# Three table stores and a combining gather in a fused graph and mixture kernel: stores in pieces or not waited for in place, gathers that read index columns directly

### What is the reference?

```python
# mixture: each node takes its two best of 16 experts
top_probs, top_idx = jax.lax.top_k(probs, 2)
top_probs = top_probs / jnp.sum(top_probs, axis=-1, keepdims=True)
dispatch = jnp.sum(jax.nn.one_hot(top_idx, n_experts, dtype=x.dtype) * top_probs[..., None], axis=-2)
...
return jnp.einsum('bseo,bse->bso', expert_out, dispatch)

# graph attention, for each of two heads
h = node_feats @ W
s_l = h @ a_l
s_r = h @ a_r
logits = s_l[src] + s_r[dst]
e = jnp.exp(-jax.nn.leaky_relu(logits, negative_slope=ALPHA))
row_sum = jax.ops.segment_sum(e, src, num_segments=N)
h_prime = jax.ops.segment_sum(e[:, None] * h[dst], src, num_segments=N)
return jax.nn.elu(h_prime / row_sum[:, None])

# slice attention, last step
return out_x @ W_out + b_out
```

### Which lines change?

Four things. The store of `node_table` is issued in two pieces and its block doesn't wait; the experts' gathers wait for it. `head_table` is stored two tiles at a time while later tiles are computed, each step in two pieces. The output is stored the same way within the last stage, and the separate block goes. The combining gathers read a column of `slot_i` as their index, take 128 rows (`slot_i` is cleared first, the last three rows are not used), have 16 buffers, and are written out without a loop.

```diff
-def node_table(nc, sem, m, name, y, table):
+def begin_node_table(nc, m):
...
-            sp.dma_start(table.rearrange("(p t) d -> p t d", t=TILES), y[:]).then_inc(stored, 16)
-            sp.wait_ge(stored, 16)
+            for lanes in SPLIT:
+                sp.dma_start(m.node_table.rearrange("(p t) d -> p t d", t=TILES)[lanes], m.y[lanes]).then_inc(m.norm_table_stored, 16)
...
+                pool.wait_ge(m.norm_table_stored, 32)
                 blocks(pool, gather)
...
-        idx = [ctx.enter_context(nc.sbuf_tensor(f"comb_idx{u}", [LANES, 1], I32)) for u in range(4)]
-        got = [ctx.enter_context(nc.sbuf_tensor(f"comb_got{u}", [LANES, DIM], F32)) for u in range(4)]
+        got = [ctx.enter_context(nc.sbuf_tensor(f"comb_got{u}", [P, DIM], F32)) for u in range(BUFS)]
...
-                def gather(u):
-                    own_waits(nc.gpsimd, m)
-                    nc.gpsimd.indirect_dma_start(got[u][:], None, m.routed[:, :],
-                                                 bass.IndirectOffsetOnAxis(ap=idx[u][:, 0:1], axis=0)).then_inc(landed[u], 16)
-
-                with pool.Fori(0, TILES // 2) as i:
-                    for u in range(4):
-                        pool.wait_ge(idx_ready, 4 * i + (u + 1))
-                        gather(u)
+                for n, (k, t) in enumerate(items):
+                    if n >= BUFS:
+                        pool.wait_ge(done, n - BUFS + 1)
+                    pool.indirect_dma_start(got[n % BUFS][:], None, m.routed[:, :],
+                                            bass.IndirectOffsetOnAxis(ap=r.slot_i[:, k, t:t + 1], axis=0)).then_inc(landed[n % BUFS], 16)
...
+                chain.link(nc.vector.memset(r.slot_i[:], 0))
...
-                sp.wait_ge(copied, STEPS)
-                sp.wait_ge(summed, 2 * STEPS)
-                sp.dma_start(m.head_table.rearrange("(p t) d -> p t d", t=TILES), rows[:]).then_inc(stored, 16)
-                sp.wait_ge(stored, 16)
+                for n in range(STEPS):
+                    tiles = slice(n * ST, (n + 1) * ST)
+                    sp.wait_ge(copied, n + 1)
+                    sp.wait_ge(summed, 2 * n + 2)
+                    for lanes in SPLIT:
+                        sp.dma_start(m.head_table.rearrange("(p t) d -> p t d", t=TILES)[lanes, tiles, :], rows[lanes, tiles, :]).then_inc(stored, 16)
+                sp.wait_ge(stored, 32 * STEPS)
...
+                for n in range(turns):
+                    tiles = slice(2 * n, 2 * n + 2)
+                    sp.wait_ge(taken, 2 * n + 2)
+                    for lanes in SPLIT:
+                        sp.dma_start(out.rearrange("(p t) d -> p t d", t=TILES)[lanes, tiles, :], m.x[lanes, tiles, :]).then_inc(stored, 16)
+                sp.wait_ge(stored, 32 * turns)
```

More of the change, by code:

```diff
@@ L120, in __init__ @@
         self.rows_landed = sem("rows_landed")
+        self.norm_table_stored = sem("norm_table_stored")
         self.steps = Chain(nc.vector, sem("vector_steps"))
@@ L929, in _ @@
                 message_low(groups - 1)
-def node_table(nc, sem, m, name, y, table):
-    stored = sem(name + "_stored")
+def begin_node_table(nc, m):
     with nc.Block() as block:
@@ L1188, in __init__ @@
         self.expert = sb("expert", [LANES, TOP, TILES])
-        self.slot_i = sb("slot_i", [LANES, TOP, TILES], I32)
+        self.slot_i = sb("slot_i", [P, TOP, TILES], I32)
         self.node_of_slot = sb("node_of_slot", [P, MOE_BLOCKS], I32)
@@ L1504, in moe_combine @@
 def moe_combine(nc, sem, m, r):
-    idx_ready = sem("comb_idx_ready")
-    landed = [sem(f"comb_landed{u}") for u in range(4)]
+    BUFS = 16
+    items = [(k, t) for t in range(TILES) for k in range(TOP)]
+    landed = [sem(f"comb_landed{u}") for u in range(BUFS)]
     done = sem("comb_done")
     with ExitStack() as ctx:
-        idx = [ctx.enter_context(nc.sbuf_tensor(f"comb_idx{u}", [LANES, 1], I32)) for u in range(4)]
-        got = [ctx.enter_context(nc.sbuf_tensor(f"comb_got{u}", [LANES, DIM], F32)) for u in range(4)]
+        got = [ctx.enter_context(nc.sbuf_tensor(f"comb_got{u}", [P, DIM], F32)) for u in range(BUFS)]
         with nc.Block() as block:
@@ L1527, in _ @@
             @block.vector
             def _(dve):
[L1529 to L1537, removed]
-                                                   ALU.mult, ALU.add).then_inc(done, 1)
@@ L1540, in statistics @@
[L1540 to L1557, removed]
+                for n, (k, t) in enumerate(items):
+                    dve.wait_ge(landed[n % BUFS], 16 * (n // BUFS) + 16)
+                    if k:
+                        dve.wait_ge(done, n)
+                    nc.vector.scalar_tensor_tensor(m.x[:, t, :], got[n % BUFS][0:LANES], r.gate[:, k, t:t + 1], m.x[:, t, :],
+                                                   ALU.mult, ALU.add).then_inc(done, 1)
+                    if k:
+                        dve.wait_ge(done, n + 1)
+                        nc.vector.bn_stats(m.stats[:, t, :], m.x[:, t, :])
@@ L1572, in mixture @@
         layer_norm(nc, sem, m, "ln_b", m.x, m.y, with_stats=False)
-        node_table(nc, sem, m, "norm_table", m.y, m.node_table)
+        begin_node_table(nc, m)
         moe_gates(nc, sem, m, io, r)
@@ L1581, in _ @@
                 chain = m.steps
+                chain.link(nc.vector.memset(r.slot_i[:], 0))
                 for a in range(TOP):
                     chain.link(nc.vector.tensor_scalar(node[:, a * TILES:(a + 1) * TILES], m.node[:], -float(NODE_MID), None, ALU.add))
-                chain.link(nc.vector.scalar_tensor_tensor(r.slot_i[:].rearrange("p a t -> p (a t)"), blk[:], float(P), pos[:], ALU.mult, ALU.add))
+                chain.link(nc.vector.scalar_tensor_tensor(r.slot_i[0:LANES].rearrange("p a t -> p (a t)"), blk[:], float(P), pos[:], ALU.mult, ALU.add))
         def finish(dve, chain, tables):
@@ L1956, in __init__, with slice_attention @@
         self.norm = sb("norm", [P, PAIRS])
-def slice_attention(nc, sem, m, io):
+def slice_attention(nc, sem, m, io, out):
     with ExitStack() as ctx:
@@ L1969, in slice_attention @@
         token_attention(nc, sem, m, io, s)
-        slices_out(nc, sem, m, io, s)
+        slices_out(nc, sem, m, io, s, out)
 def slice_tokens(nc, sem, m, io, s):
@@ L2332, in _, with slices_out @@
                 nc.vector.tensor_copy(s.mixed[:], mo_ps[:]).then_inc(taken, 1)
-def slices_out(nc, sem, m, io, s):
+def slices_out(nc, sem, m, io, s, out):
     staged = sem("so_staged")
@@ L2342, in slices_out @@
     biased = sem("so_biased")
+    stored = sem("out_stored")
     with ExitStack() as ctx:
@@ L2349, in slices_out, with _ @@
         with nc.Block() as block:
+            @block.sync
+            def _(sp):
+                for n in range(turns):
[4 more added lines that the diff above has]
+                sp.wait_ge(stored, 32 * turns)
             @block.tensor
@@ L2435, in gather_and_update @@
         node_mlp(nc, sem, m, io, by_src)
[L2438 to L2445, removed]
 def gnn_moe_gat_slice_kernel(nc, io_gine, io_moe, io_gat, io_slice, out):
@@ L2465, in gnn_moe_gat_slice_kernel @@
         graph_attention(nc, sem, m, io_gat, by_src)
-        slice_attention(nc, sem, m, io_slice)
-        store_output(nc, sem, m, out)
+        slice_attention(nc, sem, m, io_slice, out)
 GINE = ["x", "src", "dst", "edge_attr_256"] + ["L0_gnn_" + n for n in
```

### What did one profiled run look like?

How to read it: one execution, slowest core, us unless ns; L and a number is a source line. 1 busy time by engine, 2 the same in 40 slices (tenths; PEclk the granted TensorE clock), 3 DMA queues, 4 the chain that set the end, 5 groups by cost and what they waited for, 6 DMA issues and landing times. The chain is left out here.

```text
span 2791.5 us, 46568 instructions
## 1 busy us (share of the span) xinstructions
PE 2090.2 (75%) x13095; PEld 1806.7 (65%) x13096; DVE 1650.7 (59%) x4813; ACT 1008.1 (36%) x1931; POOL 1409.8 (51%) x1131
## 2 busy tenths in 40 slices
PE   3599989999999999919349999951366766662966
PEld 2588878888888888819338888851344444441855
DVE  5477776766666666666264444444555555556962
ACT  1244444544544444414115555530122222221311
POOL 1487787877877777720001111125377777770000
PEclk9799999999999999969569999985677667675978
DMA  6566666666666666550037677742233333361000
GB/s 166 137 122 132 128 126 131 133 132 129 133 130 132 131 132 128 113 115 1 38 106 236 237 240 245 245 139 57 70 90 89 90 88 92 90 86 31 1 9 37
DMA packets 186354, 325.62 MB, mean 117 GB/s; under 512 B 30014, under 2 KB 111723, under 8 KB 185298
## 3 DMA queue, kind: packets, MB, share of 16 engines
q0 software_dynamic: 85280, 141.65, 25.5%
q1 hardware_dynamic: 100118, 181.83, 21.0%
q10 hardware_dynamic: 900, 1.50, 0.2%
HBM read 260.52 MB, written 64.30 MB: 116 GB/s over the span
## 5 line engine op out<-in xcount | busy, mean ns | idle before, releaser
L631 POOL DMA_INDIRECT edge_sums<-edge_agg,edge_slot x316 | 553.9, 1753 | 174.8 <-issue 78.0
L1769 POOL DMA_INDIRECT att_got<-head_table,att_idx x352 | 404.5, 1149 | 143.7 <-issue 107.0
L622 POOL DMA_INDIRECT edge_nf<-node_table,edge_node_idx x316 | 325.7, 1031 | 152.4 <-issue 88.1
L750 ACT ACTIVATE edge_whole<-edge_h_ps,edge_b 128x512 f32<-128x512 f32 x316 | 216.5, 685 | 480.5 <-PE edge_h_ps L467 477.0
L465 PE MATMUL edge_e_ps<-edge_w_high,edge_hid_low 128*128 128x256 f32 x1264 | 356.7, 282 | 0.1
L466 PE MATMUL edge_e_ps<-edge_w_low,edge_hid_high 128*128 128x256 f32 x1264 | 355.8, 282 | 0.0
L467 PE MATMUL edge_e_ps<-edge_w_high,edge_hid_high 128*128 128x256 f32 x1264 | 355.4, 281 | 0.0
L1799 PE MATMUL att_s_ps<-att_w,att_hot 128*125 128x258 f32 x704 | 276.8, 561 | 4.6 <-issue 3.5
L465 PE MATMUL edge_h_ps<-edge_eat_high,edge_w_low 128*128 128x512 f32 x632 | 248.9, 394 | 23.6 <-DVE edge_eat_low L810 23.6
L1361 POOL DMA_INDIRECT moe_rows<-node_table,moe_idx x54 | 51.7, 958 | 398.4 <-DVE moe_idx L1472 398.1
L467 PE MATMUL edge_h_ps<-edge_eat_high,edge_w_high 128*128 128x512 f32 x632 | 252.3, 399 | 0.0
(11 more groups left out here) (344 smaller groups left out, 4526.5 us busy)
## 6 DMA issues: line engine op xcount, KB each, us to landing
moe_w<-in_L_ffn_w_dram SPq DMA_DIRECT2D x162, 512.0 KB, 4.7
edge_ea<-in_edge_attr_dram SPq DMA_DIRECT2D x77, 448.0 KB, 5.1
edge_dst_row<-dst_rows SPq DMA_DIRECT2D x79, 256.0 KB, 4.5
routed<-moe_out SPq DMA_DIRECT2D x54, 128.0 KB, 6.2
att_got<-head_table,att_idx POOLq DMA_INDIRECT x352, 2.8
edge_nf<-node_table,edge_node_idx POOLq DMA_INDIRECT x316
edge_sums<-edge_agg,edge_slot POOLq DMA_INDIRECT x316
edge_ea<-in_edge_attr_dram SPq DMA_DIRECT2D x77, 64.0 KB, 5.4
```

Of the source, the lines that this page charges most:

```text
L622: pool.indirect_dma_start(nf[u][:, j, :], None, m.node_table[:, :], bass.IndirectOffsetOnAxis(ap=node_idx[u][:, j:j + 1], axis=0)).then_in ...
L631: pool.indirect_dma_start(m.sums[k][:, :], bass.IndirectOffsetOnAxis(ap=slot[u][:, j:j + 1], axis=0), agg[u][:, j, :], None, compute_op=AL ...
L750: act.activation(whole[c][:], h_ps[:, c % 2, 0:N], ACT.Relu, bias=b1[:, c:c + 1]).then_inc(hid_whole, 1)
L1769: pool.indirect_dma_start(got[v][:, j, :], None, m.head_table[:, :], bass.IndirectOffsetOnAxis(ap=idx[v][:, j:j + 1], axis=0)).then_inc(la ...
```

### How long did it take before?

| what | value |
|---|---|
| median of three runs | 2793.99 us (2787.79 to 2800.44) |
| profiled execution | 2793.28 us |
| its span in the trace | 2791.5 us |
| PE busy | 2090.2 us, 75% |
| DVE busy | 1650.7 us, 59% |
| POOL busy | 1409.8 us, 51% |
| ACT busy | 1008.1 us, 36% |
| highest rate of DMA in one of 40 slices | 245 GB/s |
| `node_table`, `head_table`, `out` stores (one DMA each) | 2500.0, 2519.5, 2500.0 KB |
| combining gathers | 40, from 1862.0 to 1922.8 us, 4.1 us from issue to landing |

### What was predicted before the run?

The prediction took four places where nothing else runs, three stores and the combining gathers, as all on the path: 18 + 18 + 12 + 10 = 58 us, so 2793.99 - 58 gives 2736 us, between 2724 and 2752.

### Faster or slower?

Run time went down by 2.5%.

The changed kernel takes 2723.89 us (median of four runs, 2718.02 to 2725.66) where the kernel before takes 2794.43 us (four runs of its own, 2787.79 to 2800.44). The ratio is 0.9753, with a 95% interval of 0.9733 to 0.9774: 70.5 us less, and between 63 and 75 us by the interval. The profiled execution took 2718.02 us, with a span of 2716.3 us in the trace.

What follows compares the result with a forecast made beforehand.

Steps and rivals of the forecast that it cites:

- the waits named: VectorE waits for combining gathers, which wait for index copies; the gates' first matmul waits for `gate_b`, queued behind the store.
- the four terms: Savings at output store, head table, node table and combining gathers: 18 + 18 + 12 + 10 = 58 us, all on the path.
- Output store: Last stage: the store leaves the path except its last piece, 250 KB in about 3 us; 18 of 21 us go.
- Head table: Head-table stage: two-tile pieces, 258 KB per about 2.4 us (108 GB/s), keep up with the stage; 18 us go.
- Node table: Before the gates: 2.56 MB stored in about 10 us instead of 21; first gate matmul some 11 to 12 us earlier.
- Combining gathers: Combining stage: 128-row gathers come each 1.28 us, no longer waiting for index copies; 40 x 0.24 = 10 us go.
- The way to the other side: Combining stage: written-out gathers reading a strided index column take 2.9 us each, losing 55 us and more; ends near 2801 us.

### Why was the prediction right, and where it was too small?

The forecast was 2736 us (2724 to 2752), 58 us less than 2794; the kernel took 2723.89 us, 70.5 us less than 2794.43, at the lower end of the range (0.1 us under it). Direction, places and the waits named held, and each of the four terms was too small, three of them by 1 to 2 us and the gathers' by 3.

The main cause of the gain: a store of 125 partitions kept about five of 16 DMA engines busy (DMA share 0.29) and took 21 us, three times, while no engine computed; and 40 gathers of 125 rows took 1.2 us each where 128 rows take 0.95 us. Hiding the head table's and the output's store under the stages that compute them gives 39.0 us, cutting the node table's store (into pieces of 112 and 13 partitions) and issuing it without a wait 13.1 us, and the gathers 13.0 us: 65.1 us in the trace.

- **Output store, forecast 18 us, measured 20.1 us.** The forecast was that only the last piece stays, for about 3 us. It does: the program ends 2.3 us after that piece's issue, against 21.0 us before. The other 1.4 us are the stage itself, 48.7 us up to its last store here and 50.1 us before. They aren't the change's doing: the kernel before took 48.6 us for it when only its combining gathers had 128 rows, and the changed kernel 50.3 us when only the gates' loads stood ahead of the store. With the pieces stored but not cut by partitions the gain was 18.5 us; with the big store only cut, behind its stage and still waited for, it was 10.3 us.
- **Head table, forecast 18 us, measured 18.9 us.** The forecast was that pieces of two tiles keep up with the stage that makes them. They do: from the last piece's issue to the first index copy of the attention stage it is 4.0 us, where the one big store had 22.9. Even pieces of all 125 partitions do: not cut, the gain was 17.0 us.
- **Node table, forecast 12 us, measured 13.1 us.** The step that mattered was that `gate_b`'s load stands behind the store in SyncE's queue, so that the first gate matmul comes when the store is through and not at once. That held: the first gate matmul came 24.0 us after the store's issue before; with the missing wait alone it came 21.1 us after it, with the cut alone 13.7 us, with both 10.9 us, and with the gates' loads issued ahead of the store it came 3.0 us after theirs. The rate was right: with the store cut and still waited for, it took 10.5 us at 244 GB/s, where 245 GB/s and about 10 us were forecast, and that alone made the gates 10.3 us earlier. Too small was what the missing wait adds: 2.8 us more, where the forecast left 1 us or less. The gates' loads need 3.0 us of their own from the first issue to the first gate matmul, in the kernel before as well (1356.16 to 1359.14 us, the line below), and without the wait these 3 us pass under the store. The Trainium skill, "DMA: Bandwidth & Descriptors", section "Issuing engines are not separate DMA queues", says that DMAs started from several engines run on the same 16 DMA engines and interleave. The store and the gates' loads all came from SyncE here, so no run shows whether another issuing engine would have helped.

```profile
1356.16 0.41 SPq L1224 DMA_DIRECT2D gate_w<-in_L_ffn_gate_w_dram  x1
```

- **Combining gathers, forecast 10 us, measured 13.0 us.** This is the term that was mis-sized most. The time from one gather to the next (the pitch) was forecast to fall from 1.52 to 1.28 us. For before it was read from two gathers; over all 40 it is (1922.8 - 1862.0) / 39 = 1.56 us, since every few gathers one takes 1.3 to 1.4 us. After it is 1.26 us, so 11.8 us go there rather than 10. The remaining 1.2 us lie ahead of the first and behind the last gather, landing in 2.7 us instead of 4.1 among them. That the number of rows is what counts was right: put back to 125 rows, the changed kernel took 2732.54 us and its combining stage 11.0 us more. That gathers would no longer wait for index copies was true and worth little: with 128 rows alone, loop, copies and four buffers kept, the stage already had 12.0 of its 13.0 us. VectorE stayed ahead, as forecast: it waited for each of the 40 gathers, 28.1 us together. The gathers of the kernel before and of the changed kernel (least, median and greatest ns on GpSimd, first and last start):

```profile
L1519 POOL DMA_INDIRECT comb_got<-routed,comb_idx x40: 1180/1202/1431, 1862.0 to 1922.8; - x40
...
L1521 POOL DMA_INDIRECT comb_got<-routed,mix_slot_i x40: 949/953/957, 1843.2 to 1892.2; - x40
```

- **The way to the other side**, written-out gathers with a strided index column at 2.9 us each, didn't happen: they take 0.949 to 0.957 us each, and start one each 1.26 us. No run shows a gather of this kind at 2.9 us.

The four terms give 65.1 us where 58 were forecast. The last 5.4 us up to the difference of medians aren't explained by the change; they are within what untouched stretches differ from one trace to the next, and 65.1 us lie in the interval of 63 to 75 us.

### What carries over to other kernels?

Read the DMA share of a store that stands alone: 0.29 with one big transfer in flight means that few engines carry it, and a cut at a multiple of 16 partitions halves its time without any overlap (21 to 10.6 us). Before a wait is taken away, look at what is issued next on the same queue: a small load behind a big store inherits the store's time, so issue the load first (7.9 us at the gates in the trace here, which the total doesn't show). Gathers by index should have 128 or 112 rows rather than 125, even if some of them are thrown away.

### What did the runs show that wasn't expected?

- A cut and a missing wait are worth very different shares at different places: 10.3 and 2.9 us of 13.1 at the gates, 10.3 and 18.5 us of 20.1 at the output. They add up where a load still queues behind the store, and replace each other where the store is hidden.
- A gather's time on GpSimd isn't monotonic in its rows: 0.93 us for 112, 1.20 us for 125, 0.95 us for 128.
- The attention stage took 515.6 us in one trace and 526.7 to 532.3 us in the others, at least 11 us apart with the same code in that stage, which is as much as one of the smaller gains studied here. In the short one the stage's 352 gathers took 388.6 us of GpSimd, in the kernel before 404.5 us; why isn't known.
